# Three shared-expert steps moved behind the routed experts, their weights reloaded, in an attention and mixture-of-experts kernel

### Which function is being tuned?

```python
# x: (4, 256, 256); 16 heads, 4 kv heads of 128; 16 experts of inner size 176, top 4; shared expert of inner size 704
mod = (silu(c) @ wmod).reshape(4, 6, 1, 256);  sa, ca, ga, sb, cb, gb = fields of mod
ga, gb = (sign * maximum(abs, 0.25) for each)
x = x + ga * attention(layernorm(x) * (1 + ca) + sa)           # causal, rotary, grouped heads
h = layernorm(x) * (1 + cb) + sb                                # 1024 tokens of 256
shared = (silu(h @ Wg.T) * (h @ Wu.T)) @ Wd.T * sigmoid(h @ sgate.T)
top_w, top_ids = top_k(softmax(h @ gate_w.T), 4)
routed = sum over e of coef[e] * (silu(h @ W1[e].T) * (h @ W3[e].T)) @ W2[e].T
out = x + gb * (shared + routed)
```

### Which lines change?

Steps 9, 10 and 11 run after the tiles. For them the weights of chunks 3 to 5 and the split activations of batches 2 and 3 (saved to DRAM as soon as they exist) are loaded again while tiles 38 to 41 are loaded, into space of experts 0 to 4 that is no longer read, and split again at tiles 40 to 44. Steps 6 to 8 end the first accumulation group of batches 2 and 3, and steps 9 to 11 form a second one, which DVE applies (`late_out`) after it has finished batch 0. POOL's work on batch 3 waits for that. The gate and up products of step 9 stand between the last two down products of the tiles. In the last batch's routing, the slots of batch 2 are computed earlier on DVE and their scatters start earlier on POOL; the ranks of batch 3 move ahead of step 6; two of the nine weight pieces split in the shared stage get their low part from POOL, and ACT takes up to two pieces for one step.

```diff
+        LATE = 3
+        EARLY = STEPS - LATE
+        LATE_BATCHES = (2, 3)
+        LATE_LOADS = (38, 39, 40, 41)
+        LATE_SPLITS = (40, 41, 42, 43, 44)
-        BY_POOL = tuple([1] + list(range(SHARED_AT, EXPERTS_AT)))
+        BY_POOL = tuple([1] + list(range(SHARED_AT, EXPERTS_AT)) + [EXPERTS_AT, EXPERTS_AT + 3])
 # PE, after attention
             down(4)
+            pe.wait_ge(rexp_ok, BATCH)
+            ranks(b)
             pe.wait_ge(y_read, BATCH)
             gate_or_up(6, 0)
             gate_or_up(6, 1)
             down(5)
-            pe.wait_ge(rexp_ok, BATCH)
-            ranks(b)
             gate_or_up(7, 0)
             gate_or_up(7, 1)
+            totals()
             down(6)
             gate_or_up(8, 0)
-            totals()
+            table_transposes()
             gate_or_up(8, 1)
             down(7)
-            gate_or_up(9, 0)
-            table_transposes()
-            gate_or_up(9, 1)
-            down(8)
-            gate_or_up(10, 0)
-            gate_or_up(10, 1)
-            down(9)
-            gate_or_up(11, 0)
-            down(10)
             x_transposes(0)
             x_transposes(1)
-            down(11)
+            down(8)
...
                     if i > 0:
                         expert_down(i - 1, expert_of[i - 1])
+                gate_or_up(9, 0)
+                gate_or_up(9, 1)
                 expert_down(TILES - 1, expert_of[TILES - 1])
+                gate_or_up(10, 0)
+                gate_or_up(10, 1)
+                down(9)
+                gate_or_up(11, 0)
+                down(10)
+                down(11)
 # ACT, at the end of a tile (DVE has late_split_lo at the same place)
+                if i in LATE_SPLITS:
+                    late_split_hi(LATE_SPLITS.index(i))
 # DVE
+            def late_out(b):
+                n = LATE_BATCHES.index(b)
+                dve.wait_ge(down_ok, STEPS)
+                dve.wait_ge(fin_added, BATCH)
+                for t in range(NT):
+                    i = nc.vector.scalar_tensor_tensor(late_add[:, n, t, :], y2_ps[b][:, t, :], sig[:, b, t:t + 1], gb[:, b, :], ALU.mult, ALU.mult)
+                i.then_inc(late_step, 1)
+                dve.wait_ge(late_step, n + 1)
+                nc.vector.tensor_tensor(xs[:, b], xs[:, b], late_add[:, n], ALU.add).then_inc(late_ok, 1)
...
                 nc.vector.tensor_tensor(xs[:, b], summed[:, 0, b], xs[:, b], ALU.add).then_inc(x2_ok, 1)
+                if b == 0:
+                    late_out(2)
+                    late_out(3)
+                    dve.wait_ge(late_ok, 2)
 # POOL
+            split_lo(EXPERTS_AT)
+            split_lo(EXPERTS_AT + 3)
             for t in range(NT):
                 for k in range(TOP_K):
                     scatter(b, t, k)
...
+            pool.wait_ge(late_ok, 2)
             pool.wait_ge(summed_in[b], 16 * SUMS)
```

More of the change, by code:

```diff
@@ L181, in build @@
         with ExitStack() as scope:
+            sgu_late = at(scope, "sgu_late", [P, 3, 2, KC, 2, P], F32R)
+            hT_late = at(scope, "hT_late", [P, 2, KC, HALF], F32R)
+            sdn_late = at(scope, "sdn_late", [P, 3, HID], F32)
+            act_late = at(scope, "act_late", [P, 2, 2, HALF], F32)
+            late_add = at(scope, "late_add", [P, 2, NT, HID], F32)
             summed = at(scope, "summed", [P, SUMS, BATCH, NT, HID], F32)
@@ L195, in build @@
         prod = [on_act[:, r, 1, :] for r in range(2)]
+        silu_late = [act_late[:, r, 0, :] for r in range(2)]
+        prod_late = [act_late[:, r, 1, :] for r in range(2)]
+        h_rows = nc.dram_tensor("h_rows", (2, P, KC * SEQ), F32).ap()
         x_rows = nc.dram_tensor("x_rows", (BLOCKS * P, ROW), F32).ap()
@@ L246, in build @@
         sdn_in = sem("sdn_in")
+        h_saved, late_hi, late_lo, sdn_late_in, late_step, late_ok = (sem(n) for n in (
+            "h_saved", "late_hi", "late_lo", "sdn_late_in", "late_step", "late_ok"))
+        late_in = [sem(f"late_in{j}") for j in range(5)]
         x_read, xt_ok, x_hi, x_lo, gu_ok, sl_ok, act_ok, at_ok, at_hi, at_lo, yt_ok, out_of_ok = (sem(n) for n in (
@@ L308, in piece_with, with silu_at, prod_at, late_raw @@
             return max(at[x] for x in range(e + 1))
-        BY_POOL = tuple([1] + list(range(SHARED_AT, EXPERTS_AT)))
+        BY_POOL = tuple([1] + list(range(SHARED_AT, EXPERTS_AT)) + [EXPERTS_AT, EXPERTS_AT + 3])
+        def silu_at(s):
+            return silu[s % 2] if s < EARLY else silu_late[s % 2]
+        def prod_at(s):
+            return prod[s % 2] if s < EARLY else prod_late[s % 2]
+        def late_raw(j):
+            return raw[:, j // 2, (j % 2) * 512:(j % 2) * 512 + 512]
+        def late_hi_lo(j):
+            if j < 3:
+                return [sgu_late[:, j, k].rearrange("p k g n -> p (k g n)") for k in range(2)], late_raw(j)
+            at = slice((j - 3) * SEQ, (j - 2) * SEQ)
+            return [hT_late[:, k, :, at] for k in range(2)], late_raw(j).rearrange("p (c n) -> p c n", c=KC)
         def wait_split(engine, i):
@@ L347, in build @@
         STEPS = 2 * SHARED_CHUNKS
+        LATE = 3
+        EARLY = STEPS - LATE
+        LATE_BATCHES = (2, 3)
+        DEAD = 4
+        LATE_LOADS = (38, 39, 40, 41)
+        LATE_PARTS = 5
+        LATE_SPLITS = (40, 41, 42, 43, 44)
         HALF_STEPS = (SHARED_CHUNKS - 1, STEPS - 1)
@@ L411, in _ @@
                 if i == SHARED_AT + RAW - 1:
+                    sp.wait_ge(h_ok, norm2(LATE_BATCHES[0]) + 1)
+                    sp.dma_start(h_rows[0].rearrange("p (c n) -> p c n", c=KC), hbuf2[:, :, :]).then_inc(h_saved, 16)
                     sp.wait_ge(q_ok, UNITS * BATCH)
@@ L416, in _ @@
                 load_expert_piece(i)
+                if i == EXPERTS_AT + 2:
+                    sp.wait_ge(h_ok, norm2(LATE_BATCHES[1]) + 1)
+                    sp.dma_start(h_rows[1].rearrange("p (c n) -> p c n", c=KC), hbuf2[:, :, :]).then_inc(h_saved, 16)
             sp.wait_ge(table_ok, 1)
@@ L431, in _ @@
                             load_expert_piece(LAST_AT + j)
+                    if t == LATE_LOADS[0]:
+                        wait_split(sp, PIECES - 1)
+                        sp.wait_ge(yt_ok, 8 * DEAD)
+                        sp.wait_ge(h_saved, 32)
+                        sp.dma_start(late_raw(0), up_d[SHARED_ORDER[3]]).then_inc(late_in[0], 16)
+                        sp.dma_start(late_raw(1), up_d[SHARED_ORDER[4]]).then_inc(late_in[1], 16)
+                    if t == LATE_LOADS[1]:
+                        sp.dma_start(late_raw(2), up_d[SHARED_ORDER[5]]).then_inc(late_in[2], 16)
+                    if t == LATE_LOADS[2]:
+                        sp.dma_start(late_raw(3), h_rows[0]).then_inc(late_in[3], 16)
+                        sp.dma_start(late_raw(4), h_rows[1]).then_inc(late_in[4], 16)
+                    if t == LATE_LOADS[3]:
+                        for n in range(3):
+                            sp.dma_start(sdn_late[:, n, :], down_d[SHARED_ORDER[3 + n]]).then_inc(sdn_late_in, 16)
             for s in range(SUMS):
@@ L603, in gate_or_up @@
                     pe.wait_ge(prod_ok, s if s - 1 not in HALF_STEPS else s - 1)
+                if s == EARLY and i == 0:
+                    pe.wait_ge(act_ok, TILES)
+                    pe.wait_ge(late_lo, LATE_PARTS)
+                w = sgu[:, n] if s < EARLY else sgu_late[:, s - EARLY]
                 k = 0
@@ L606, in gate_or_up @@
                     for ws, xsel in PASSES:
-                        mm = nc.tensor.matmul(ps[:, :], sgu[:, n, ws, kc, i, :], hT[:, xsel, kc, half * HALF:(half + 1) * HALF],
-                                              start=(k == 0), stop=(k == 3 * KC - 1))
+                        x = hT[:, xsel, kc, half * HALF:(half + 1) * HALF] if s < EARLY else hT_late[:, xsel, kc, :]
+                        mm = nc.tensor.matmul(ps[:, :], w[:, ws, kc, i, :], x, start=(k == 0), stop=(k == 3 * KC - 1))
                         k += 1
@@ L615, in down @@
                     pe.wait_ge(sdn_in, 16 * SHARED_CHUNKS)
+                if s == EARLY:
+                    pe.wait_ge(sdn_late_in, 16 * 3)
+                    pe.wait_ge(out_of_ok, TILES)
                 n, half, rows = s % SHARED_CHUNKS, s // SHARED_CHUNKS, rows_of(s)
+                w = sdn[:, n] if s < EARLY else sdn_late[:, s - EARLY]
                 for t in range(4):
-                    mm = nc.tensor.matmul(y2_ps[2 * half + t // 2][:, t % 2, :], prod[s % 2][rows, t * P:(t + 1) * P],
-                                          sdn[rows, n, :], start=(n == 0 and t % 2 == 0), stop=(n == SHARED_CHUNKS - 1), skip_group_check=True)
+                    mm = nc.tensor.matmul(y2_ps[2 * half + t // 2][:, t % 2, :], prod_at(s)[rows, t * P:(t + 1) * P],
+                                          w[rows, :], start=((n == 0 or s == EARLY) and t % 2 == 0),
+                                          stop=(n == SHARED_CHUNKS - 1 or s == EARLY - 1), skip_group_check=True)
                 mm.then_inc(down_ok, 1)
@@ L634, in expert_gate_up @@
```

(99 more changed lines are left out.)

### What does the profiler show before the change?

One profiled execution on the slowest core, in us unless ns is written; L12 is line 12 of the kernel. 1 busy time (PEld: TensorE's weight loads), 2 busy tenths in 40 slices (PEclk: granted clock), 3 DMA queues, 4 the chain that ended last, 5 costly groups with the idle time before them and its releaser, 6 DMA issues.

```text
span 480.5 us, 9094 instructions
## 1 busy us (share of the span) xinstructions
PE 416.9 (87%) x2555; PEld 369.8 (77%) x2555; DVE 306.9 (64%) x1040; ACT 269.4 (56%) x759; POOL 298.9 (62%) x248
## 2 busy tenths in 40 slices
PE   3598889999979799999999999999788999999600
PEld 3597678899868687887878888878678899999600
DVE  3726766456777687757677563569857766666326
ACT  2436577676656756675756861643467665565400
POOL 1466766848546466877768973565345677777713
PEclk9999989999989999999999999999989999999955
DMA  7940149999960000000000223365668778787674
GB/s 248 375 157 2 30 152 347 337 340 339 340 207 2 23 0 2 25 24 26 24 1 24 91 87 102 97 201 145 186 167 156 112 132 131 128 131 115 67 229 132
DMA packets 55448, 65.30 MB, mean 136 GB/s; under 512 B 3560, under 2 KB 48744, under 8 KB 55400
## 3 DMA queue, kind: packets, MB, share of 16 engines
q1 hardware_dynamic: 47096, 54.04, 36.8%
q0 software_dynamic: 8304, 10.69, 14.0%
HBM read 29.09 MB, written 35.62 MB: 135 GB/s over the span
## 4 chain that ended last, share of the span: by engine, by line
PE 50%; DVE 17%; ACT 12%; issue 9%; DMA 5%; POOL 3%; SPq 2%; ACTq 0%; DVEq 0%; POOLq 0%
PE bank L641 9%; PE bank L665 6%; PE bank L607 6%; PE bank L468 4%; PE bank L618 4%; PE bank L544 4%; ACT probs L923 3%; ACT work L903 2%; PE bank L487 2%; PE bank L653 2%; PE bank L502 2%; DVE bank L1187 2%; DMA causal<-causal_dram 2%; ACT probs L921 2%; PE bank L513 2%
## 5 line engine op out<-in xcount | busy, mean ns | idle before, releaser
L1672 POOL DMA_INDIRECT sums<-out_of,ids x47 | 73.4, 1561 | 37.3 <-ACT out_of L1065 27.7
L1637 POOL TENSOR_TENSOR probs<-probs,rsum 128x768 f32<-128x768 f32 x32 | 47.0, 1469 | 69.0 <-DVE rsum L1196 68.9
L641 PE MATMUL bank<-w_all,xT 128*128 x282 | 57.6, 340 | 4.9 <-DVE xT L1393 3.8
L544 PE MATMUL bank<-wo,oT 128*128 128x256 f32 x256 | 60.8, 380 | 0.0
L468 PE MATMUL bank<-hT,wq 128*128 128x256 f32 x384 | 56.8, 300 | 0.1
L468 PEld LDWEIGHTS bank<-hT,wq 128*128 128x128 f32 x384 | 51.8, 204 | 1.7 <-DVE work L1170 0.8
L544 PEld LDWEIGHTS bank<-wo,oT 128*128 128x128 f32 x256 | 46.6, 190 | 5.5
L641 PEld LDWEIGHTS bank<-w_all,xT 128*128 128x128 f32 x282 | 44.8, 191 | 7.2 <-issue 7.2
L665 PE MATMUL bank<-w_all,aT 88*128 x282 | 45.8, 299 | 0.0
L1615 POOL TENSOR_TENSOR work<-work,sinT 128x512 f32<-128x512 f32 x32 | 43.9, 1373 | 0.0
L921 ACT ACTIVATE probs<-bank,nmax 128x128 f32<-128x128 f32 x64 | 23.7, 370 | 35.8 <-DVE nmax L1187 35.5
(11 more groups left out here) (194 smaller groups left out, 980.5 us busy)
## 6 DMA issues: line engine op xcount, KB each, us to landing
x_rows<-blank SPq DMA_DIRECT2D x4, 4968.0 KB, 36.4
x_of_tile<-x_rows SPq DMA_DIRECT2D x47, 138.0 KB, 2.6
raw<-gate_up_dram SPq DMA_DIRECT2D x10, 512.0 KB
sums<-blank SPq DMA_DIRECT2D x3, 1152.0 KB, 8.0
summed<-sums SPq DMA_DIRECT2D x12, 256.0 KB, 5.2
raw<-down_dram SPq DMA_DIRECT2D x8, 352.0 KB
raw<-wq_dram SPq DMA_DIRECT2D x4, 512.0 KB
wo<-wo_dram SPq DMA_DIRECT2D x4, 512.0 KB, 9.7
```

The lines of the kernel that those rows point to most:

```text
L544: mm = nc.tensor.matmul(y_ps[:, t, :], oT[:, j, t * P:(t + 1) * P], wo[:, 2 * p + j, :], start=(p == 0 and j == 0 and t == 0), stop=(p == ...
L641: mm = nc.tensor.matmul(gu_ps[t % 2], xT[:, t % 2, xsel, kc, :], w_gu[:, e, ws, kc, :, :].rearrange("p e g n -> p (e g) n"), start=(k == 0 ...
L1637: nc.gpsimd.tensor_tensor(e, e, by, ALU.mult).then_inc(norm_ok, 1)
L1672: nc.gpsimd.indirect_dma_start(sums_d[t % SUMS][:, :], bass.IndirectOffsetOnAxis(ids[:, t % IDS:t % IDS + 1], 0), out_of[:, t % 4, :], Non ...
```

### How fast was the old version?

| | |
|---|---|
| median of the timed runs | 478.21 us |
| the profiled execution: its own time, its span | 482.31 us, 480.5 us |
| TensorE (PE) busy in the span | 416.9 us, 87% |
| DVE, ACT, POOL busy | 306.9, 269.4, 298.9 us |
| chain that ended last: PE, DVE, ACT, DMA | 50%, 17%, 12%, 5% |

### Did it help?

The kernel now needs 1.3% more time.

| | before | after |
|---|---|---|
| median of the timed runs | 477.95 us (476.8 to 483.22, 4 runs) | 486.31 us (484.98 to 488.08, 4 runs) |
| ratio, 95% interval | 1 | 1.0126 (1.0076 to 1.0176) |
| the profiled execution: its own time, its span | 482.31, 480.5 us | 485.0, 483.2 us |

The account below looks back on a forecast made before the run. The prediction took PE to bound the kernel where work is removed, with tile 0 also needing the scattered rows. Its terms were 478.2 - 8.5 + 5.5 + 1 = 476.2 us; it predicted 476.0 us, range 470.5 to 481.

Parts of the forecast that it names:

- Wins about 7 us: Start of tile 0: with scattered rows landing near 332.5, it starts near 335.5 instead of 342.3, winning about 7 us.
- The end of the scatters: Batch 3's eight scatters on POOL, before tile 0: their end moves from 329.6 to about 327.5.
- The row load behind four weight loads holds the first tiles less: 1.5 us more.: First tiles: shared-stage pieces are split sooner, so the row load delays these tiles less, winning 1.5 us more.
- The extra splits at five tiles may cost 1 us.: Late tiles: splitting the reloaded weights and activations again at five tiles may add 1 us.
- The tail grows by about 5.5 us.: End of the kernel: delayed last down product, late additions and POOL's waiting batch 3 work add about 5.5 us.
- The additions of the late result: End, on DVE: four products and two additions for two batches, ahead of batches 1 and 2, about 3 us.
- The 2.8 us of step 9's products ahead of the last down product: End, on PE: step 9's gate and up products delay the last down product and last sum by some 2.8 us.
- -8.5: Start of the tile stage: the gain at tile 0 and from the row load together, 8.5 us.
- The other way that the prediction named, 484 us: Rival: scatters and weight splits, not PE, hold tile 0; 3 us won there, late splits cost 3; no chance given.

### Why was the prediction wrong?

The forecast was 476.0 us, a gain of half a per cent; measured was a loss of 1.26%. The main cause of the measured outcome: the 12.5 us of TensorE work taken out of the shared stage were worth almost nothing there, while the late part that replaces them costs 7.2 us. With the three steps simply deleted from the kernel before, the ratio to it was 1.0018; deleted from the changed kernel, with its new order of the routing, 0.9975; the complete change stands at 1.0126.

- *"Wins about 7 us" at tile 0.* The reasoning, that the scattered rows and not TensorE would hold tile 0, was right, and TensorE did wait 7.97 us for them. The end of the scatters was put at 327.5 and stands at 327.44, but that is luck: attention ended 3.75 us sooner in that execution. Counted from there, the last scatter ended 1.6 us later than before, because the first started behind a weight split newly given to GpSimd and one took 3.88 us instead of 0.96. Tile 0 came 5.45 us sooner.
- *"The row load behind four weight loads holds the first tiles less: 1.5 us more."* This is the step that failed. Before, those loads were issued one at a time over 6.6 us, beneath shared steps that were still running. After, they left together, 1.7 MB in 1.9 us, because they are queued behind the wait for the rows; tile 3's rows needed 7.8 us and TensorE waited 4.20, then ran at the lower clock. By tile 10 the change was 0.95 us behind the kernel before instead of 8.5 ahead, and in three more executions with the same loads between 0.1 and 1.9 ahead. With two of the loads issued before that wait and two after tile 3's rows, tile 10 came 4.7 us ahead of the kernel before in the complete kernel and 4.8 without the late part, and there the ratio was 0.9894. So that gain was real and was lost to the order of the queue.
- *"The extra splits at five tiles may cost 1 us."* The splits were priced, the reloads not at all. With reloads and splits alone put back into the kernel without a late part it took 3.2 us more (1.0042 against 0.9975). The indirect DMAs that add a tile's output to its sum take 4.0 us in the median; beside the reloads one took 6.9, and VectorE waited 2.65 us for it. The Trainium skill, page "DMA: Bandwidth & Descriptors", section "Queues, rings and completion order", says that each DMA engine takes packets in turn from the queues that have work for it. The sum that took 6.9 us beside the reloads agrees with that; no run here shows the turn-taking itself.
- *"The tail grows by about 5.5 us."* Too much: 4.0 us by the ratios, 2.4 in the trace. The additions of the late result, put at 3 us, were right (3.1 us by the ratios with and without them). The 2.8 us of step 9's products ahead of the last down product cost about 1, since the last sum's DMA instruction would have waited for the one before it in any case.

In numbers, the predicted -8.5, +5.5 and +1 were -1.2, +4.0 and +3.2 us. The other way that the prediction named, 484 us, was right that rows and not TensorE hold tile 0 and that 3 us would be lost at the late splits. Its agreement with the measured ratio times 478, 484.0, is in part luck: it let 3 us be won where 1.2 came of it, the tail of 5.5 in it was 1.5 too large, and it did not name the load queue.

What stays open: whether VectorE's last instructions for the table of tiles hold back the scatter that took 3.88 us (in all seven executions that have such a long scatter it ends 0.2 us behind them), how the 3.2 us divide between reloads and splits, and how the 0.9975 of the changed kernel without its late part divides between the new order of the routing and the noise.

### What carries over to other kernels?

A busy engine at 100% in front of a stage does not mean that the stage starts when it is done: list what else the first tiles need, and ask for each when it could come if the busy engine were gone. When a long computation is removed, look at the loads that used to trickle out beneath it in an in-order queue: they may now leave at once, ahead of a small load that everything waits for. Work moved to a "free" place brings its operands along; price their reload against the small DMAs that pace that place, and price the additions that merge its result at the end, where nothing hides them.

### What did the runs show of the hardware?

- A GpSimd operation and VectorE's two-input subtractions slow each other, and the delay falls on one instruction of one of the two. VectorE's split in three parts took 3.54 us at 311.17 beside GpSimd's split, where it took 1.36 us in the kernel before; 2.41 us of it are the smallest part, 128x64, which took 0.22 before. Two parts of 128x192 took 2.66 us beside GpSimd's addition, and 0.76 before. The other way round, a GpSimd addition of 128x512 took 2.39 us beside VectorE's splits at 329.99 in the kernel before, and 1.28 at its shortest. The Trainium skill, page "GPSIMD Engine Reference", section "Specifications", states that the two share their SBUF interfaces, with contention for VectorE instructions in a 2-port mode or with two SBUF inputs; these rows agree. Moving a split from VectorE to GpSimd therefore did not free VectorE for its whole length.
- The granted clock fell to 0.50 of full speed, 1.2 GHz, while TensorE waited for the first rows (0.74 in 328 to 330 us, 0.50 in 330 to 334), and six expert matmuls took 2.12 us after the second wait, 1.2 us at 2.4 GHz: a wait of 4 us cost another 0.9 us on those six alone. A wait does not always cost the clock: at tile 38 it fell to 0.50 in two of the four executions with the reloads and stayed at 1.00 in the other two, though in one of these VectorE had waited 3.70 us for the sum.
